# Decay and scan of a state space layer in halves of 512, in a ring of three banks, with a third bank for turned tiles

### Which function is being tuned?

```python
delta = jax.nn.softplus(delta @ Wdt.T + b_dt)
A = -jnp.exp(A_log)
dA = jnp.exp(delta[..., None] * A)                     # "decay"
bx = delta[..., None] * Bm[:, :, None, :] * x[..., None]   # "drive"

def step(h, inp):
    dAi, bxi, ci = inp
    h = dAi * h + bxi
    return (h, jnp.einsum('ben,bn->be', h, ci))
_, ys = jax.lax.scan(step, h0, (dA_t, bx_t, c_t))
```

### What was edited?

The decay is made and scanned in halves of 512 tokens. Three buffers of one bank replace two of two banks, and the bank that comes free is a third one for turned tiles. Of a unit's two scans one stands in the even slot and one in the odd, each followed by the sum of that slot; the second starts from the last value of the first, read from `h`, and waits for a semaphore that the first raises. A backward unit begins with the later half. GpSimd's drive and its ring of three are unchanged. The placements of the side work in `AT` and the order of the uses of the other two banks were made anew; those tables are left out below.

```diff
@@ -17,10 +17,10 @@
-N_DECAY = 2
+N_DECAY = 3
 N_DRIVE = 3
 N_B_ROW = 2
-N_H_T = 2
+N_H_T = 3
...
@@ -867,7 +867,7 @@
         carried_h = sb("carried_h", [P, N, EC])
         mix_t = work[0:NX, 2 * half:2 * half + L]
 
-        decay = [ctx.enter_context(nc.psum_tensor(f"decay{i}", [P, L], F32)) for i in range(N_DECAY)]
+        decay = ctx.enter_context(nc.psum_tensor("decay", [P, N_DECAY, BANK], F32))
         h_t = [ctx.enter_context(nc.psum_tensor(f"h_t{i}", [P, ED], F32)) for i in range(N_H_T)]
         side = [ctx.enter_context(nc.psum_tensor(f"side{i}", [P, BANK], F32)) for i in range(N_SIDE)]
 
@@ -898,6 +898,7 @@
         neg_a_set = sem("neg_a_set")
         decay_made = sem("decay_made")
         drive_made = sem("drive_made")
+        first_scanned = sem("first_scanned")
         scanned = sem("scanned")
         h_kept = sem("h_kept")
         own_res_in = [sem(f"own_res_in{s}") for s in range(NH)]
@@ -1007,6 +1008,11 @@
             hs = (k - WHOLE) // (EC // NH)
             part, n = divmod(hs, N)
             return hs, part, n, (NH - 1 - part) * BANK
+
+        def part_of_scan(k, r):
+
+            at = NH - 1 - r if (k // EC // N) % 2 else r
+            return slice(at * BANK, (at + 1) * BANK)
 
         def h_half(hs):
             return h[:, hs // 2 % 2, :, hs % 2 * BANK:(hs % 2 + 1) * BANK]
@@ -1341,36 +1347,48 @@
 
         def dve_program(dve):
             def scan_unit(k):
+
+                dve.wait_ge(decay_made, NH * k + 1)
+                dve.wait_ge(drive_made, k + 1)
+                if k < WHOLE:
+                    gn = k // EC
+                    if gn >= 2:
+                        dve.wait_ge(turned, (gn - 1) * TB)
+                else:
+                    hs, part, n, _ = half_state(k)
+                    if hs < 4:
+                        dve.wait_ge(turned, (SPLIT * N - 1 + hs // 2) * TB)
+                    else:
+                        dve.wait_ge(turned, SPLIT * TILES + (hs - 3) * QB)
+                        dve.wait_ge(h_kept, min(hs - 3, N))
+                    if part:
+                        dve.wait_ge(h_kept, n + 1)
+                scan(k, 0).then_inc(first_scanned, 1)
+
+            def scan_rest(k):
+                dve.wait_ge(decay_made, NH * k + NH)
+                if k < WHOLE:
+                    dve.wait_ge(first_scanned, k + 1)
+                scan(k, 1).then_inc(scanned, 1)
+
+            def scan(k, r):
+                its_decay, its_drive = decay[:, (NH * k + r) % N_DECAY, :], drive[:, k % N_DRIVE, :]
                 if k >= WHOLE:
-                    return scan_halves(k)
+                    hs, part, n, _ = half_state(k)
+                    c = k % (EC // NH) * NH + r
+                    return dve.e.tensor_tensor_scan(h_half(hs)[:, c, ::-1], its_decay[:, ::-1],
+                                                    its_drive[:, r * BANK:(r + 1) * BANK][:, ::-1],
+                                                    carried_h[:, n, c:c + 1] if part else 0.0, ALU.mult, ALU.add)
                 gn, c = divmod(k, EC)
-                o, a, v = h[:, gn % 2, c, :], decay[k % N_DECAY][:, :], drive[:, k % N_DRIVE, :]
+                its = part_of_scan(k, r)
+                o, v, before = h[:, gn % 2, c, its], its_drive[:, its], 0.0
                 if (gn // N) % 2:
-                    o, a, v = h[:, gn % 2, c, ::-1], decay[k % N_DECAY][:, ::-1], drive[:, k % N_DRIVE, ::-1]
-                dve.wait_ge(decay_made, k + 1)
-                dve.wait_ge(drive_made, k + 1)
-                if gn >= 2:
-                    dve.wait_ge(turned, (gn - 1) * TB)
-                dve.e.tensor_tensor_scan(o, a, v, 0.0, ALU.mult, ALU.add).then_inc(scanned, 1)
-
-            def scan_halves(k):
-                hs, part, n, _ = half_state(k)
-                dve.wait_ge(decay_made, k + 1)
-                dve.wait_ge(drive_made, k + 1)
-                if hs < 4:
-                    dve.wait_ge(turned, (SPLIT * N - 1 + hs // 2) * TB)
-                else:
-                    dve.wait_ge(turned, SPLIT * TILES + (hs - 3) * QB)
-                    dve.wait_ge(h_kept, min(hs - 3, N))
-                if part:
-                    dve.wait_ge(h_kept, n + 1)
-                for r in range(NH):
-                    c = k % (EC // NH) * NH + r
-                    its = slice(r * BANK, (r + 1) * BANK)
-                    op = dve.e.tensor_tensor_scan(h_half(hs)[:, c, ::-1], decay[k % N_DECAY][:, its][:, ::-1],
-                                                  drive[:, k % N_DRIVE, its][:, ::-1],
-                                                  carried_h[:, n, c:c + 1] if part else 0.0, ALU.mult, ALU.add)
-                op.then_inc(scanned, 1)
+                    if r:
+                        before = h[:, gn % 2, c, its.stop:its.stop + 1]
+                    return dve.e.tensor_tensor_scan(o[:, ::-1], its_decay[:, ::-1], v[:, ::-1], before, ALU.mult, ALU.add)
+                if r:
+                    before = h[:, gn % 2, c, its.start - 1:its.start]
+                return dve.e.tensor_tensor_scan(o, its_decay, v, before, ALU.mult, ALU.add)
 
             def sum_tile(i):
                 w, n, tb = state_of(i)
@@ -1560,8 +1578,11 @@
 
             for s in range(plan.first, plan.end):
                 k, odd = divmod(s, 2)
-                if not odd and 0 <= k < NU:
-                    scan_unit(k)
+                if 0 <= k < NU:
+                    if odd:
+                        scan_rest(k)
+                    else:
+                        scan_unit(k)
                 i = s - 2 * EC
                 if 0 <= i < NW * TILES and not by_pool(i):
                     sum_tile(i)
@@ -1570,27 +1591,24 @@
 
 
         def act_program(act):
-            def feed_decay(k):
-                if k >= WHOLE:
-                    return feed_halves(k)
-                gn, c = divmod(k, EC)
-                w, n = divmod(gn, N)
+            def feed_decay(i):
+
+                k, r = divmod(i, NH)
+                if k < WHOLE:
+                    gn, c = divmod(k, EC)
+                    w, n = divmod(gn, N)
+                    its = part_of_scan(k, r)
+                else:
+                    w, (hs, part, n, t) = SPLIT, half_state(k)
+                    c = k % (EC // NH) * NH + r
+                    its = slice(t, t + BANK)
                 act.wait_ge(done["neg_a"], 1)
                 act.wait_ge(delta_in[c], 16 * (w + 1))
-                if k >= N_DECAY:
-                    act.wait_ge(scanned, k - N_DECAY + 1)
-                act.e.activation(decay[k % N_DECAY][:, :], delta[:, c, :], ACT.Exp,
+                if i >= N_DECAY:
+                    before, its_r = divmod(i - N_DECAY, NH)
+                    act.wait_ge(scanned if its_r else first_scanned, before + 1)
+                act.e.activation(decay[:, i % N_DECAY, :], delta[:, c, its], ACT.Exp,
                                  scale=neg_a[:, c, w % 2, n:n + 1]).then_inc(decay_made, 1)
-
-            def feed_halves(k):
-                hs, part, n, t = half_state(k)
-                act.wait_ge(scanned, k - N_DECAY + 1)
-                for r in range(NH):
-                    c = k % (EC // NH) * NH + r
-                    act.wait_ge(delta_in[c], 16 * (SPLIT + 1))
-                    op = act.e.activation(decay[k % N_DECAY][:, r * BANK:(r + 1) * BANK], delta[:, c, t:t + BANK],
-                                          ACT.Exp, scale=neg_a[:, c, SPLIT % 2, n:n + 1])
-                op.then_inc(decay_made, 1)
 
             def keep_h(i):
                 act.wait_ge(scanned, WHOLE + (i + 1) * (EC // NH))
@@ -1852,9 +1870,8 @@
 
             act.e.preload_act_table_set("natural_log_exp_and_others")
             for s in range(plan.first, plan.end):
-                k, odd = divmod(s, 2)
-                if odd and 0 <= k + N_DECAY < NU:
-                    feed_decay(k + N_DECAY)
+                if 0 <= s + N_DECAY - 1 < NH * NU:
+                    feed_decay(s + N_DECAY - 1)
                 hs, into = divmod(s - 2 * WHOLE - 5, 2 * EC // NH)
                 if not into and 0 <= hs < N:
                     keep_h(hs)
@@ -2115,7 +2132,7 @@
                     w, c = index
                     sp.wait_ge(done["delta_store"], 16 * nth("delta_store", w, c))
                     if w:
-                        sp.wait_ge(decay_made, (w - 1) * UNITS + (N - 1) * EC + c + 1)
+                        sp.wait_ge(decay_made, NH * ((w - 1) * UNITS + (N - 1) * EC + c + 1))
                     sp.e.dma_start(delta[:, c, :], delta_dram[w % 2, c]).then_inc(delta_in[c], 16)
                 elif piece == "b_row_load":
                     row, = index
@@ -2172,7 +2189,7 @@
                         if b == LAST and j == 0:
                             sp.wait_ge(drive_made, WHOLE)
                         elif b == LAST:
-                            sp.wait_ge(decay_made, WHOLE + N * EC // NH)
+                            sp.wait_ge(decay_made, NH * WHOLE + N * EC)
```

(126 more changed lines are left out.)

153 lines of the change are left out of this document (26 added, 127 removed), and 615 rows, old and new, of tables (AT, BANK_USE).

### What does the profiler show before the change?

One profiled execution on the slowest core, in us unless ns is written; L12 is line 12 of the kernel. 1 busy time (PEld: TensorE's weight loads), 2 busy tenths in 40 slices (PEclk: granted clock), 3 DMA queues, 4 the chain that ended last, 5 costly groups with the idle time before them and its releaser, 6 DMA issues.

```text
span 4459.9 us, 55050 instructions
## 1 busy us (share of the span) xinstructions
PE 3683.5 (83%) x18192; PEld 2602.0 (58%) x18192; DVE 3695.0 (83%) x3776; ACT 2895.3 (65%) x4171; POOL 3508.3 (79%) x2085
## 2 busy tenths in 40 slices
PE   4767887888879898798889888988978889779877
PEld 1444455666556665576555675566655665557656
DVE  3999999888898979889799888989889797989510
ACT  4555665677657766677666777668766676667533
POOL 3898887987878978888887979889787888878511
PEclk7867896899879999799989898999989998889978
DMA  6222432457424663266443575436643575327545
GB/s 194 94 82 71 144 135 72 163 179 241 146 96 164 206 220 128 102 198 219 155 139 107 188 231 172 146 124 230 214 130 107 177 236 162 126 92 222 169 166 176
DMA packets 375781, 704.86 MB, mean 158 GB/s; under 512 B 31937, under 2 KB 205514, under 8 KB 371530
## 3 DMA queue, kind: packets, MB, share of 16 engines
q1 hardware_dynamic: 363210, 667.79, 46.0%
q0 software_dynamic: 12288, 33.57, 2.3%
HBM read 529.82 MB, written 171.44 MB: 157 GB/s over the span
## 4 chain that ended last, share of the span: by engine, by line
PE 36%; DVE 19%; POOL 15%; issue 15%; ACT 10%; DMA 5%; SPq 1%; DVEq 0%; another core or an unknown queue 0%; POOLq 0%; ACTq 0%
PE h_t L1159 8%; POOL drive L1878 8%; DVE h L1354 8%; PE side L1330 6%; DVE y L1387 6%; PE side L1193 5%; PE side L1322 4%; POOL y L1896 2%; POOL xs_dram L1953 2%; ACT decay L1582 2%; PE side L1246 2%; DMA expert_w<-in_w 2%; PE side L1230 1%; POOL work L1965 1%; PE side L1221 1%
## 5 line engine op out<-in xcount | busy, mean ns | idle before, releaser
L1878 POOL TENSOR_TENSOR drive<-xu,b_row 128x1024 f32<-128x1024 f32 x960 | 2259.3, 2364 | 218.8 <-DVE h L1354 214.0
L1354 DVE TENSOR_TENSOR_SCAN h<-decay,drive 128x1024 f32<-128x1024 f32 x960 | 2188.3, 2280 | 98.1 <-POOL drive L1878 65.9
L1159 PE MATMUL h_t<-ident,h 128*128 128x128 f32 x8192 | 1405.5, 306 | 509.7 <-DVE y L1387 333.9
L1159 PEld LDWEIGHTS h_t<-ident,h 128*128 128x128 f32 x8192 | 1084.6, 157 | 1034.8 <-DVE y L1387 517.9
L1582 ACT ACTIVATE decay<-delta,neg_a 128x1024 f32<-128x1024 f32 x960 | 1071.5, 1118 | 632.6 <-DVE h L1354 607.1
L1387 DVE SCALAR_TENSOR_TENSOR y<-h_t,c_col,y 128x512 f32<-128x512 f32 x1488 | 1074.3, 736 | 268.6 <-PE h_t L1159 263.4
L1896 POOL TENSOR_TENSOR y<-y,scaled 128x512 f32<-128x512 f32 x496 | 632.2, 1275 | 323.5 <-ACT scaled L1613 320.5
L1193 PE MATMUL side<-prep_work,conv_diag 128*128 128x512 f32 x960 | 465.2, 609 | 24.4 <-DMA prep_work<-xz_dram 20.8
L1613 ACT ACTIVATE scaled<-h_t,c_col 128x512 f32<-128x512 f32 x496 | 340.1, 686 | 149.2 <-PE h_t L1159 146.7
L1322 PE MATMUL side<-xn_t,expert_w 128*128 128x128 f32 x2688 | 357.4, 280 | 23.6 <-DMA expert_w<-in_w 13.0
L1330 PE MATMUL side<-expert_w,work 128*128 128x256 f32 x1304 | 334.1, 403 | 21.4 <-issue 9.8
(11 more groups left out here) (204 smaller groups left out, 4088.2 us busy)
## 6 DMA issues: line engine op xcount, KB each, us to landing
expert_w<-in_w SPq DMA_DIRECT2D x350, 512.0 KB, 4.5
b_row<-b_dram SPq DMA_DIRECT2D x240, 512.0 KB
x_dram<-xu SPq DMA_DIRECT2D x16, 2048.0 KB, 7.7
delta_dram<-prep_work SPq DMA_DIRECT2D x64, 512.0 KB
delta<-delta_dram SPq DMA_DIRECT2D x64, 512.0 KB, 4.5
ys_dram<-work SPq DMA_DIRECT2D x40, 512.0 KB, 6.2
work<-xs_dram SPq DMA_DIRECT2D x38, 512.0 KB, 4.9
h<-in_w SPq DMA_DIRECT2D x34, 512.0 KB
```

The costliest lines, as they stand in the source:

```text
L1159: t = pe.e.transpose(h_t[i % N_H_T][:, c * P:(c + 1) * P], its_h[:, c, :], ident[:, :])
L1354: dve.e.tensor_tensor_scan(o, a, v, 0.0, ALU.mult, ALU.add).then_inc(scanned, 1)
L1878: op = pool.e.tensor_tensor(drive[:, k % N_DRIVE, :], xu[:, w % 2, c, :], b_row[:, row % N_B_ROW, :], ALU.mult)
```

### How fast was the old version?

| | before |
|---|---|
| median of 3 runs | 4456.09 us (4434.81 to 4460.29) |
| the profiled execution, its own time | 4461.36 us |
| its span | 4459.9 us |
| granted TensorE clock, mean | 0.88 |
| PE busy | 3683.5 us (83%) |
| VectorE (DVE) busy | 3695.0 us (83%) |
| GpSimd (POOL) busy | 3508.3 us (79%) |
| ScalarE (ACT) busy | 2895.3 us (65%) |
| chain that ended last, by engine | PE 36%, DVE 19%, POOL 15%, issue 15%, ACT 10% |

### What was predicted before the run?

VectorE, TensorE and GpSimd hold each other in step in the passes, with the cost on VectorE's path. 140 + 30 - 150 - 60 = -40 us there, perhaps 10 us gained in the last pass, about -50: 4406 us, range 4310 to 4570.

### Faster or slower?

New time over old: 0.9953, so close to no change.

| | before | after |
|---|---|---|
| median of 14 runs each | 4448.61 us (4434.81 to 4468.18) | 4429.80 us (4417.58 to 4442.28) |
| ratio, 95% interval | | 0.9953 (0.9938 to 0.9968) |
| span of the profiled execution | 4459.9 us | 4428.0 us |
| VectorE busy, idle (span less busy) | 3695.0, 764.9 us | 3814.1, 613.9 us |
| ScalarE busy | 2895.3 us | 3078.4 us |

The change makes the kernel faster by 0.5%, about 20 us. The profiled pair, one execution each, differs by 31.9 us: the one before ran some 12 us above the median of its kernel, so a difference of that size between stages says little. Among the experiments further down, one of the four runs of the whole change with the old placements took 7305.13 us, a slow run that its ratio leaves out; the other three have a median of 4591.46 us, where the table has 4592.49 for all four.

A forecast was written before the change was run, and what follows sets the result against it.

The forecast's parts named there:

- The shorter lead at each state: At each new state the last half scan ends just one sum and one half scan before the tile is needed; no size.
- +140 for the halves: VectorE in the passes: two half scans cost 184 us more over 960 units, estimated at 140 us net of overlap.
- +30 for later decay: VectorE's scans in the passes: 30 us more waiting for decay, as the 31.9 us may double.
- -150 for waits for turned tiles: VectorE's sums in the passes: 150 of the 263.4 us of waiting for turned tiles go.
- -60 for side work that TensorE delivers earlier: The passes: side products that TensorE delivers earlier return 60 us more.
- the last pass, on its own: The last pass, whose scans are halves already, gains perhaps 10 us.
- about the lead it had: ScalarE does more but has room; three halves give the decay about its earlier lead, though its 31.9 us may double.
- The rival: Shorter lead at each state keeps VectorE waiting as before; only 170 us of cost remain: 4626 us; slower had chance 0.34.
- 192 ns a unit: VectorE's scans: two halves take 1205 + 1267 = 2472 ns, 192 ns above the whole scan, 184 us over 960 units.

### Why was the prediction right in direction and wrong in size?

**Main cause.** Cutting the scans costs time on VectorE's path, and the third bank for turned tiles (the transposed blocks that VectorE sums) returns it only with the placements (the table of the slots in which all other work stands) that were made for it. With the cut alone, in the kernel before, the time rose by 109 us. With the halves and their new order, but the old placements and two banks for turned tiles, it was 188 us above the kernel before; with the third bank added, 144 us. With the third bank and the new placements it was 20 us below; and with the new placements, but without the third bank, 339 us above. The gain of 0.5% is what is left of two large terms: a cost of 188 us for the halves and their order, and a return of about 207 by bank and placements together.

**The direction.** A time of 4406 us was predicted, 50 us below; 4429.8 us was measured, 20 us below. Of the three outcomes that had chances, faster (0.44), within 1% (0.22) and slower (0.34), the one held least likely came. The pace had been put down to VectorE and TensorE waiting for each other's banks. That holds: TensorE's waits for an emptied bank went from 333.9 to 262.1 us and VectorE's sums wait 73.9 us for turned tiles instead of 263.4. The shorter lead at each state was named too, without a term: TensorE's waits for the last scan of a state rose from 60.4 to 228.9 us.

**The step that failed.** The prediction looked for the gain in the passes with cut scans, -40 us, by four terms that leave the placements out: +140 for the halves, +30 for later decay, -150 for waits for turned tiles, -60 for side work that TensorE delivers earlier. The passes came out 14.8 us longer. Three of the terms were too kind: the halves cost 170.8 us there, 13 of them for work moved in; the scans wait 61.3 us longer for decay and drive; and all other idle time returned 18.9 us and not 60. The placements had no term at all, and they carry 163 us between the same kernels. With the old ones the sums' waits for tiles fell too, to 134.3 us, but the scans waited 126.1 us for decay, where it was 31.9, and the kernel lost 144 us. A queue that is one buffer longer lets TensorE run ahead by one more tile; these runs fit the reading that the static order decides whether it then does something that another engine waits for. Which pieces of the order decide it was not tried.

**The terms of the sum**, by VectorE's time in the profiled pair, in the fifteen passes with cut scans (rounded):

| term | predicted, us | measured, us |
|---|---|---|
| scans in halves, net of overlap | +140 | busy time 3399.9 to 3532.8, and 37.8 of gaps between halves: +170.8 (13 of it moved in) |
| sums' waits for turned tiles | -150 | 270.8 to 72.5: -198.3 |
| scans' waits for decay | +30 | 31.9 to 82.9: +51.0 |
| scans' waits for drive | not foreseen | 65.9 to 76.2: +10.3 |
| all other idle time, side products among it | -60 | 71.8 to 52.9: -18.9 |
| the passes together | -40 | +14.8 |
| the last pass, on its own | -10 | -22.7 |
| the end behind it | not foreseen | -22.3 |

The waits for tiles fell by 48 us more than foreseen, against 103 us that the other terms missed by, and the last pass and the end gave 35 us more. That the total came within 24 us of the forecast is luck, misses of opposite sign, and so in part is the direction: the passes alone went the other way. ScalarE's decay is 1400.8 us in 2048 instructions where it was 1071.5 + 83.4 in 1088, and its ring covers one and a half units instead of two, so the prediction's "about the lead it had" was too kind.

**Where it was gained.** The prediction put -40 us into the passes with cut scans and -10 into the last one. The first scan of the last pass came 14.8 us later after the first scan of all than before, about as much as the 13 us of VectorE's work that the new placements moved from the last pass into these: the cut about paid for itself there, and no more. The last pass, whose scans are halves in both kernels, gained 22.7 us up to its last sum, and the rest of the program 22.3 us. In the last pass VectorE has 40 instructions less; with the new placements and only two banks it took 254 to 260 us, as long as before or little less, so this gain needs the third bank as well. TensorE's granted clock was higher there, 0.96 against 0.91; what that alone gave is not shown. The last stage has no scans and 88 matmuls less, and with the new placements it took 258 to 261 us in three other arrangements of scans and banks, with the old ones 270 to 281 us in four: that part is the placements' alone.

**The rival** of the prediction, 4626 us, had the waits for tiles unchanged and only the cost left. Its time came close to what the change does with the old placements (4592 us), but not for its reason: the waits fell there too, to 134.3 us, and waits for decay (126 us, where it was 31.9) took their place.

**Counting the cost of a cut.** The cut was priced at 192 ns a unit (one scan of 1024 and its one or two sums), less an overlap where a sum stands between the halves. In the timeline it is 0.12 us with a sum between and 0.32 us without, or 211 us if all units ran as undisturbed as these; 140 us had been said, and the passes show 158 without the work moved in. With the four of sixteen tiles that GpSimd adds moved by one, so that a sum of VectorE always stands between the halves, a unit with one sum took 2.94 us instead of 3.16, but VectorE's idle time rose by 72 us and the kernel took 46 us longer. The Trainium skill, page "VectorE: DVE Perf Modes", section "Rules for kernel authors", advises for chained operations on VectorE to minimise their number and not the semaphores. The trace agrees on the first, with 204 us more in the durations of the same scans; on the second it differs and shows a price: a second half that waits for the first one's semaphore starts 1.25 to 1.32 us after it, a sum that doesn't wait for it after 1.13 us.

### What carries over to other kernels?

In a kernel with a static order, a deeper ring and the order that uses it are one change: here the same bank was worth 44 us under one set of placements and 357 us under another, so neither can be priced alone. Price a split of a long instruction on the pacing engine by its starts in the timeline, once for each kind of neighbour, and the waits that may pay for it by what ends them. And look at which stage a small net gain comes from, and whether work moved between the stages: here the passes that the change was about came out 15 us longer, with 13 us of moved work in them, and the gain lay behind them.

### What did the runs show of the hardware?

- A scan of 1024 takes 2280 ns, two of 512 take 1214 + 1277 ns, and the one that starts from a value in memory is the longer by 63 ns.
- With no wait between them, instructions on VectorE start before the one in front has ended: a sum 1.13 us after the start of a scan of 1.22 us. A second half that waits for the first starts 0.10 us after its end in the kernel after, where it waits for its decay too, and 0.04 us after it with the halves alone, where it waits for that one semaphore (1.25 us after a start, 1.21 us long).
- The mean granted TensorE clock was mostly lower where TensorE waited longer for VectorE to empty its banks: 0.897 in the kernel after (262.1 us), 0.88 before (333.9), 0.877 with the halves alone (407.5), 0.858 with the new placements and two banks (580.4). The whole change with the old placements breaks the order: 0.885 with 190.5 us.
